# A graph layer whose gathers run on GpSimd: single-row loads by SP and ScalarE in place of fifteen of them, one more pair of columns by TensorE, and a new order on VectorE

## The chip, the cores and the metric

One core of a Trainium2 chip runs the kernel. The metric is the device time in microseconds (us). Three runs of the kernel before took 925.61, 925.93 and 926.59 us; the median is 925.93. The profiled execution took 924.65 us, its span is 922.8 us.

## The reference

x has 6250 nodes of 96 features, edge_attr has 100,000 edges of 96 features, and the edges come sorted by dst.

```
ea   = edge_attr @ W_edge.T + b_edge
msg  = relu(x[src] + ea)
aggr = segment_sum(msg, dst, 6250)
h    = relu(((1 + eps) * x + aggr) @ W1.T + b1)
out  = layernorm(x + h @ W2.T + b2)
```

## The kernel before

The edges are cut into 98 chunks. A full chunk has 1024 edges: 128 partitions with 8 columns (edges 8p to 8p + 7 of the chunk on partition p). The last chunk has 112 partitions with 6 columns. Six slots hold the inputs of six chunks. Nodes are worked on in 49 tiles of 128 (the last has 106).

Each engine has its own program, and they meet at semaphores:

- **SP** loads sources (load_src), targets and edge attributes (load_rest) of a chunk into its slot. In the loop at L278 it waits, for chunk t, until the gathers of chunk t - 6 have landed, loads the sources, waits for the transposes and the index work of chunk t - 6, and loads the rest.
- **GpSimd** fetches x[src]: one indirect DMA (L302) for each column of a chunk, that is 128 rows of 96 floats. It waits only for the sources and for the add of chunk t - 6, which frees the slot.
- **Pairs.** In 32 chunks (3, 6, 9, ... 96) the last two columns are not gathered by GpSimd. TensorE multiplies one-hot masks with x, which is split into three bf16 pieces (L755, 49 node tiles x 2 columns = 98 matmuls for a pair). VectorE takes the indices (take_side, L496), TensorE spreads them over partitions (widen_side, L741), VectorE subtracts the row number (offset_side, L501), makes the masks (make_hots, L512) and sums the pieces (join_side, L518). The work of one pair is spread over the steps since the pair before, half of a step's share behind the transposes, half behind the projection.
- **TensorE**, step t: transpose the attributes of chunk t (L720); widen the next indices where a pair begins; one-hot sums; projection (L733); in even steps the first node matmul (L774); one-hot sums; the window of chunk t - 1, a scatter-add by a one-hot matmul (L765); the second node matmul (L781).
- **ScalarE**, step t: square root for a tile's norm, the two copies of the transposes to SBUF (L343), the two relus of chunk t - 1 (L352), the store of a finished tile (L371), the relu of a node tile (L359).
- **VectorE**, step t: a register load (L606), take_side, dst_rel and onehot of chunk t (L557, L563), norm, masks, the adds of chunk t (L534), offset_side, masks, join_side, the addition of the window of chunk t - 1 to the sums (L570), the residual and statistics of a tile.

The order on each queue is written out by hand; one_window(t) is the step of each engine. Before the steps, x is loaded, transposed and split, until about 42 us. GpSimd begins its gathers at once.

Of the kernel before, what the change touches and what calls it, by code (L numbers as in the profile page):

```python
# [6 lines left out]
I32 = mybir.dt.int32  # L7
# [9 lines left out]
W = 96  # L17
SLOTS = 6
TAKEN = 2
PAIRS = 32  # L20
PIECES = 3
BATCH = 7
LN_EPS = 1e-5


def build_gnn(nc, x, src, dst, edge_attr, w_edge, b_edge, eps, w1, b1, w2, b2, out):
# [37 lines left out]
    for i, c in enumerate(paired):  # L64
# [3 lines left out]
        for n in range(parts):  # L68
            (after_project if n % 2 else after_turn)[begin + n // 2] = (i, cut[n], cut[n + 1])

    def shape_of(t):

        return (PL, KL) if t == LAST else (P, K)

    def pooled(t):

        return KL if t == LAST else (K - TAKEN if t in pair_of else K)

    def uses(t):

# [20 lines left out]
    def tile_rows(j):  # L101

        return P if j < XT else XREST

    def summed_by(j):

        return min(2 * j + 3, CHUNKS)

    with ExitStack() as ctx:
        def sb(name, shape, dt=F32):  # L110
            return ctx.enter_context(nc.sbuf_tensor(name, shape, dt))
# [4 lines left out]
        def sem(name):  # L116
            return ctx.enter_context(nc.semaphore(name))
# [2 lines left out]
        dst_idx = [sb(f"dst_idx{s}", [P, K], I32) for s in range(SLOTS)]  # L120
        attr = [sb(f"attr{s}", [P, K, F]) for s in range(SLOTS)]
        x_src = sb("x_src", [P, SLOTS, K, F])
        side_f = sb("side_f", [P, TAKEN])
        side_off = [sb(f"side_off{m}", [P, TAKEN, P], I16) for m in range(2)]
        hots = sb("hots", [P, TILES, TAKEN, P], BF16)
# [61 lines left out]
        attr_loaded = [sem(f"attr_loaded{s}") for s in range(SLOTS)]  # L187
        gathered = [sem(f"gathered{s}") for s in range(SLOTS)]
        last_gathered = sem("last_gathered")
        rows_loaded = [sem(f"rows_loaded{j}") for j in range(3)]  # L190
# [3 lines left out]
        eps_loaded = sem("eps_loaded")  # L194
        stored = [sem(f"stored{m}") for m in range(2)]

        iotas_made = sem("iotas_made")
# [20 lines left out]
        copied = sem("copied")  # L218
        projected = sem("projected")
        added = sem("added")  # L220
        relued = sem("relued")
        dst_taken = sem("dst_taken")
        rel_made = sem("rel_made")
# [25 lines left out]
        @block.sync  # L249
        def _(sp):  # L250
            def load_src(t):

                s, (pc, kc) = t % SLOTS, shape_of(t)
                sp.dma_start(src_idx[s][0:pc, 0:kc],
                             src[bass.ds(t * CHUNK, pc * kc)].rearrange("(p k) -> p k", k=kc)
                             ).then_inc(src_loaded[s], 16)

            def load_rest(t):

                s, (pc, kc) = t % SLOTS, shape_of(t)  # L260
# [3 lines left out]
                sp.dma_start(attr[s][0:pc, 0:kc, :],  # L264
                             edge_attr[bass.ds(t * CHUNK, pc * kc), :].rearrange("(p k) f -> p k f", k=kc)
                             ).then_inc(attr_loaded[s], 16)

            load_src(0)
# [4 lines left out]
            load_rest(1)  # L273
            for j in range(PARTS):
                sp.wait_ge(x_loaded[j], 16)
            for t in range(2, SLOTS):
                load_rest(t)
            for t in range(SLOTS, CHUNKS):  # L278
# [7 lines left out]
                load_rest(t)  # L286

        @block.gpsimd
        def _(pool):
# [18 lines left out]
        def _(act):  # L308
# [53 lines left out]
            def root(j):  # L362
                n, m = tile_rows(j), j % 2
                act.wait_ge(mean_ready, j + 1)
                nc.scalar.activation(std[m][0:n, :], mean_var[m][0:n, 1:2], ACT.Sqrt, bias=ln_eps[0:n, 0:1]  # L365
                                     ).then_inc(std_ready, 1)

            def store(j):
                n, m = tile_rows(j), j % 2
                act.wait_ge(y_ready, j + 1)  # L370
                act.dma_start(out[j * P:j * P + n, :], y[m][0:n, :]).then_inc(stored[m], 16)  # L371

            def one_window(t):
                j, before = node_of(t), node_of(t - 1)
                if t == CHUNKS:
                    before = None
                if before is not None:
                    root(before)
                if t < CHUNKS:
                    copy_half(t, 0)  # L380
                    copy_half(t, 1)
                if t >= 1:
                    relu_half(t - 1, 0)
                    relu_half(t - 1, 1)
                if before is not None:
                    store(before)
                if j is not None:
                    hidden(j)
                if t >= LAST:
                    root(j)  # L390
                    store(j)

            def all_windows(t):
                if t < CHUNKS:
                    copy_half(t, 0)
                    copy_half(t, 1)
                if t >= 1:
                    relu_half(t - 1, 0)
                    relu_half(t - 1, 1)

            def node_pass(j):
                hidden(j)
# [22 lines left out]
        def _(dve):  # L425
# [103 lines left out]
            def add_half(t, h):  # L529

                pc, kc = shape_of(t)
                k0, k1 = h * HALF, min(kc, h * HALF + HALF)
                dve.wait_ge(projected, 2 * t + h + 1)
                nc.vector.tensor_tensor(msg[t % 2][0:pc, k0:k1, :],  # L534
                                        ep[h][0:pc, 0:(k1 - k0) * F].rearrange("p (k f) -> p k f", f=F),
                                        x_src[0:pc, t % SLOTS, k0:k1, :], ALU.add).then_inc(added, 1)
# [64 lines left out]
            def one_window(t):  # L601

                j, before = node_of(t), node_of(t - 1)
                begun = begun_at(t)
                if t >= 1:
                    node = dve.value_load(chunk_base_i[0:1, t - 1:t], min_val=0, max_val=TAIL)  # L606
                if begun is not None:
                    take_side(begun)
                if t < CHUNKS:
                    take_dst(t, chunk_base[:, t:t + 1], dst_rel[t % 2])  # L610
                    if t >= 2:
                        dve.wait_ge(window_summed, t - 1)
# [23 lines left out]
                if t == LAST:  # L636
                    add_chunk(t, 1)

            def all_windows(t):

                begun = begun_at(t)
                if begun is not None:
                    take_side(begun)
                if t in after_project:
                    make_hots(after_project[t])
                if t < CHUNKS:
                    add_chunk(t, NB)
                if begun is not None:
# [228 lines left out]
```

## Time and profile before

| what | value |
|---|---|
| median of three runs | 925.93 us (925.61 to 926.59) |
| profiled execution | 924.65 us, span 922.8 us |
| PE busy | 831.8 us (90%) |
| POOL (GpSimd) busy | 683.8 us (74%) |
| DVE (VectorE) busy | 601.5 us (65%) |
| ACT (ScalarE) busy | 223.7 us (24%) |
| gathers by GpSimd | 718, mean 951 ns |
| chain that ended last | POOL 46%, PE 31%, issue 16%, DVE 4% |
| DMA packets | 79,388; 81.23 MB |

Busy time leaves out what a queue does itself: register loads, semaphores, the issue of DMAs. The 16% of issue in the chain lie mostly between two gathers on GpSimd. PE's busy time runs beside that of the other engines; a high share alone does not say that it sets the end. In the rows, PE means matmuls and PEld weight loads; a name with a q (SPq, ACTq, DVEq) is the queue of the engine, where DMAs and register work are issued. The last number of a group of matmuls includes the time in which the last of them drains, so that groups overlap by some 0.16 us; from start to start is what a group takes.

### The profile page before, as it was taken

What the parts mean: (1) busy time and instruction counts of PE and PEld (TensorE: products, weight loads), DVE (VectorE), ACT (ScalarE), POOL (GpSimd) and SP (SyncE); (2) the same over time, 40 slices, a digit from 0 to 9 for tenths busy, and PEclk for the clock granted to TensorE, in tenths of its full rate; (3) what the DMA queues carried; (4) which work ended last, traced back from release to release, by engine and by line L of the source; (5) the groups of instructions that cost most, each with busy time, mean ns of one, the idle gap of its engine ahead of it and who ended that gap; (6) DMA issues with size and microseconds to landing.
All of it is one profiled execution on the core that took longest, in us unless ns stands there. A gap on an engine that the chain in (4) does not pass through costs nothing.

```text
span 922.8 us, 21040 instructions
## 1 busy us (share of the span) xinstructions
PE 831.8 (90%) x7362; PEld 739.7 (80%) x7362; DVE 601.5 (65%) x2489; ACT 223.7 (24%) x505; POOL 683.8 (74%) x726
## 2 busy tenths in 40 slices
PE   1499999999999999999998999999999999989984
PEld 1388889888888888988887887777888877878873
DVE  6956666767766666776665666665665666666642
ACT  1313222222221222222221222122222121222221
POOL 7777777777777777777777777777777777777771
PEclk9799999999999999999999999999999999999995
DMA  9233434333333333333333333333333333333210
GB/s 230 70 92 94 96 77 99 94 79 97 94 79 97 96 87 87 96 81 94 94 78 79 96 83 91 95 79 80 95 93 79 96 79 91 82 96 79 55 41 19
DMA packets 79388, 81.23 MB, mean 88 GB/s; under 512 B 55166, under 2 KB 55166, under 8 KB 79280
## 3 DMA queue, kind: packets, MB, share of 16 engines
q0 software_dynamic: 22976, 35.30, 17.9%
q1 hardware_dynamic: 42288, 39.22, 15.2%
q10 hardware_dynamic: 14016, 5.32, 2.4%
q8 instruction: 62, 1.02, 0.5%
q14 instruction: 46, 0.38, 0.1%
HBM read 77.37 MB, written 2.40 MB: 86 GB/s over the span
## 4 chain that ended last, share of the span: by engine, by line
POOL 46%; PE 31%; issue 16%; DVE 4%; DMA 1%; DVEq 1%; ACT 0%; POOLq 0%; ACTq 0%
POOL x_src L302 46%; PE side_ps L755 15%; PE ep L733 7%; PE win_ps L765 5%; PE tp L720 2%; DVE left L460 1%; DVE left L456 1%; DMA x_rows<-in_x 1%; PE win_ps L741 1%; PE node_ps L774 0%; DVE pieces L458 0%; DVEq L606 0%; DVE pieces L462 0%; PE node_ps L781 0%; DVE pieces L454 0%
## 5 line engine op out<-in xcount | busy, mean ns | idle before, releaser
L302 POOL DMA_INDIRECT x_src<-in_x,src_idx x718 | 683.1, 951 | 219.9 <-issue 217.6
L755 PE MATMUL side_ps<-pieces,hots 128*128 128x288 bf16 (+1 forms) x3136 | 417.0, 286 | 0.0
L755 PEld LDWEIGHTS side_ps<-pieces,hots 128*128 128x128 bf16 (+1 forms) x3136 | 307.2, 98 | 71.0 <-DVE hots L512 0.2
L512 DVE TENSOR_SCALAR hots<-side_off 128x256 bf16<-128x256 int16 (+1 forms) x1568 | 254.4, 249 | 1.1
L534 DVE TENSOR_TENSOR msg<-ep,x_src 128x384 f32<-128x384 f32 x196 | 103.1, 551 | 149.5 <-DMA x_src<-in_x,src_idx 116.4
L733 PE MATMUL ep<-w_edge_t,attr_t 97*128 97x96 f32 x1564 | 189.2, 274 | 4.6 <-ACT attr_t L343 4.6
L733 PEld LDWEIGHTS ep<-w_edge_t,attr_t 97*128 97x128 f32 x1564 | 184.5, 193 | 7.5 <-ACT attr_t L343 5.1
L343 ACT ACTIVATE attr_t<-tp 96x512 f32<-96x512 f32 x196 | 104.4, 581 | 322.7 <-PE tp L720 322.7
L765 PE MATMUL win_ps<-onehot,msg 128*96 128x96 f32 x1564 | 151.7, 251 | 26.1 <-DVE side_off L501 23.3
L765 PEld LDWEIGHTS win_ps<-onehot,msg 128*96 128x96 f32 x1564 | 145.7, 167 | 32.5 <-issue 27.5
L720 PE MATMUL tp<-ident,attr 128*96 128x128 f32 (+1 forms) x782 | 102.3, 274 | 4.0 <-issue 4.0
L563 DVE TENSOR_TENSOR onehot<-node_ps,dst_rel 128x768 f32<-128x768 f32 x98 | 93.6, 955 | 10.1
L352 ACT ACTIVATE msg<-msg 128x384 f32<-128x384 f32 x196 | 90.8, 515 | 1.1 <-DVE msg L534 1.1
L720 PEld LDWEIGHTS tp<-ident,attr 128*96 128x96 f32 (+1 forms) x782 | 86.7, 129 | 4.5 <-issue 4.4
L570 DVE TENSOR_TENSOR sums_t<-sums_t,win_ps 96x96 f32 x98 | 24.3, 248 | 91.0 <-PE win_ps L765 90.7
L365 ACT ACTIVATE std<-mean_var,ln_eps 128x1 f32<-128x1 f32 (+1 forms) x49 | 14.4, 294 | 213.7 <-DVE mean_var L588 201.3
L359 ACT ACTIVATE hid_t<-node_ps,b_col 96x128 f32<-96x128 f32 (+1 forms) x49 | 17.8, 362 | 135.2 <-PE node_ps L774 132.0
L557 DVE TENSOR_SCALAR dst_rel<-dst_idx,chunk_base 128x8 f32<-128x8 int32 x98 | 24.9, 254 | 28.8 <-issue 28.8
L741 PE MATMUL win_ps<-ident,side_f 128*128 128x128 f32 x64 | 13.2, 288 | 25.3 <-DVE side_f L496 25.3
L741 PEld LDWEIGHTS win_ps<-ident,side_f 128*128 128x128 f32 x64 | 6.2, 137 | 32.3 <-issue 25.9
L694 PE MATMUL tp<-ident,x_rows 128*96 128x128 f32 x48 | 10.2, 380 | 18.8 <-ACT sums_t L334 9.5
L518 DVE TENSOR_REDUCE x_src<-side_ps 128x192 f32<-128x576 f32 x32 | 24.0, 749 | 1.0 <-PE side_ps L755 0.3
(59 smaller groups left out, 202.8 us busy)
## 6 DMA issues: line engine op xcount, KB each, us to landing
attr<-in_edge_attr SPq DMA_DIRECT2D x97, 384.0 KB
x_src<-in_x,src_idx POOLq DMA_INDIRECT x718, 2.5
x_rows<-in_x ACTq DMA_DIRECT2D x4, 576.0 KB, 9.2
out<-y ACTq DMA_DIRECT2D x48, 48.0 KB
src_idx<-in_src SPq DMA_DIRECT2D x97, 4.0 KB
dst_idx<-in_dst SPq DMA_DIRECT2D x97, 4.0 KB
dst_rows<-in_dst ACTq DMA_DIRECT2D x1, 384.0 KB, 6.8
attr<-in_edge_attr SPq DMA_DIRECT2D x1, 252.0 KB
```

The source lines that it names most:

```text
L302: nc.gpsimd.indirect_dma_start(out=x_src[0:pc, s, k, :], out_offset=None, in_=x, in_offset=bass.IndirectOffsetOnAxis(ap=src_idx[s][0:pc, k ...
L343: nc.scalar.activation(attr_t[h][0:F, :].rearrange("f (k p) -> f k p", p=P)[:, 0:n, 0:pc], tp[h][0:F, :].rearrange("f (k p) -> f k p", p=P ...
L352: nc.scalar.activation(half, half, ACT.Relu).then_inc(relued, 1)
L512: nc.vector.tensor_scalar(hots[0:at, b, :, :], side_off[i % 2][0:at, :, :], float(P * b), None, ALU.is_equal).then_inc(hot_made, 1)
L534: nc.vector.tensor_tensor(msg[t % 2][0:pc, k0:k1, :], ep[h][0:pc, 0:(k1 - k0) * F].rearrange("p (k f) -> p k f", f=F), x_src[0:pc, t % SLO ...
L557: nc.vector.tensor_scalar(to[0:pc, 0:kc], dst_idx[t % SLOTS][0:pc, 0:kc], base[0:pc, :], None, ALU.subtract).then_inc(dst_taken, 1)
L563: nc.vector.tensor_tensor(onehot[m][0:pc, 0:kc, :], col_f[0:pc, 0:W].unsqueeze(1).to_broadcast([pc, kc, W]), dst_rel[m][0:pc, 0:kc].unsque ...
L720: last = nc.tensor.transpose(tp[h][0:F, c:c + pc], attr[t % SLOTS][0:pc, k, :], ident[0:pc, 0:pc])
L733: last = nc.tensor.matmul(ep[h][0:pc, n * F:n * F + F], attr_t[h][:, n * P:n * P + pc], w_edge_t[:], start=True, stop=True)
L741: last = nc.tensor.transpose(side_src[:, c * P:c * P + P], side_f[:, c:c + 1].to_broadcast([P, P]), ident[:])
L755: last = nc.tensor.matmul(side_ps[:, c, 0:PIECES * F], hots[0:at, b, c, :], pieces[0:at, b, :, :], start=(b == 0), stop=(b == XT))
L765: last = nc.tensor.matmul(win, msg[t % 2][0:pc, k, :], hot[0:pc, k, :], start=(k == 0), stop=(k == kc - 1))
```

## The change

- There are 33 pairs in place of 32, spread over chunks 3 to 92 in place of 3 to 96.
- In ten further chunks (9, 18, 29, 37, 46, 56, 65, 73, 82, 93) GpSimd gathers seven columns. SP loads the last one row by row, 128 DMAs of 384 bytes, each with an address from a register. It reads 16 indices at a time into registers, from a row of indices that it has loaded before, issues 48 rows ahead of its loop and 14 in each step of it.
- In five further chunks (20, 34, 51, 67, 84) ScalarE does the same, eight rows in each of steps 0 to 79, behind the store and ahead of the node relu.
- In those fifteen chunks VectorE adds the last column with an instruction of its own, and waits for it before the remaining three columns.
- VectorE makes the second half of the masks ahead of onehot, takes the indices of a pair one step earlier, and adds chunk t behind the window of chunk t - 1 (and ahead of the residual), where the add stood ahead of both.
- ScalarE does the square root behind the copies.
- The store of the last tile is split: 96 rows by ScalarE, 10 by SP.

The core of the diff:

```diff
-PAIRS = 32
+PAIRS = 33
+ROW_TILES = 10
+ROWS_FIRST = 48
+ROWS_EACH = 14
+ROWS_READ = 16
+ACT_TILES = 5
+ACT_ROWS = 8
...
-    FIRST_PAIR = 3
-    paired = [FIRST_PAIR + (i * (LAST - 1 - FIRST_PAIR)) // (PAIRS - 1) for i in range(PAIRS)]
+    FIRST_PAIR, LAST_PAIR = 3, LAST - 5
+    paired = [FIRST_PAIR + (i * (LAST_PAIR - FIRST_PAIR)) // (PAIRS - 1) for i in range(PAIRS)]
...
+            def load_rows(low, high):
+                for e in range(low, min(high, ROW_TILES * P)):
+                    q, p = e // P, e % P
+                    if p == 0:
+                        sp.wait_ge(row_src_loaded[q % 2], 16 * (q // 2 + 1))
+                        if q >= 2:
+                            sp.wait_ge(added, 2 * rowed[q - 2] + 2)
+                    if p % ROWS_READ == 0:
+                        _, rows[:] = nc.values_load_multi_w_load_instructions(
+                            row_src[q % 2][0:1, p:p + ROWS_READ], engines=[mybir.EngineType.SP],
+                            min_val=0, max_val=N - 1,
+                            skip_runtime_bounds_check_because="every source is a row of x")
+                    sp.dma_start(x_row[q % 2][p:p + 1, :], x[bass.ds(rows[p % ROWS_READ], 1), :]
+                                 ).then_inc(row_loaded[q % 2], 16)
...
+            load_rows(0, ROWS_FIRST)
             for t in range(SLOTS, CHUNKS):
...
                 load_rest(t)
+                load_rows(ROWS_FIRST + u * ROWS_EACH, ROWS_FIRST + u * ROWS_EACH + ROWS_EACH)
+            sp.wait_ge(y_ready, TILES)
+            sp.dma_start(out[XT * P + SPREAD:N, :], y[XT % 2][SPREAD:XREST, :]).then_inc(end_stored, 16)
...
+            def load_rows(t):
+                q, p = t * ACT_ROWS // P, t * ACT_ROWS % P
+                if q < ACT_TILES:
...
+                    for r in range(ACT_ROWS):
+                        act.dma_start(x_act[q % 2][p + r:p + r + 1, :], x[bass.ds(rows[r], 1), :]
+                                      ).then_inc(act_loaded[q % 2], 16)
...
-                if before is not None:
-                    root(before)
                 if t < CHUNKS:
                     copy_half(t, 0)
                     copy_half(t, 1)
+                if before is not None:
+                    root(before)
...
                 if before is not None:
                     store(before)
+                load_rows(t)
                 if j is not None:
                     hidden(j)
...
+                if h == 1 and (t in row_tile_of or t in act_tile_of):
+                    k1 = K - 1
...
+                    nc.vector.tensor_tensor(msg[t % 2][:, k1, :], ep[h][:, (k1 - k0) * F:HALF * F], column[:],
+                                            ALU.add).then_inc(row_added, 1)
...
-                if begun is not None:
-                    take_side(begun)
+                if t in after_project:
+                    make_hots(after_project[t])
...
-                if t in after_project:
-                    make_hots(after_project[t])
-                if t < LAST:
-                    add_chunk(t, 1)
+                if begun_at(t + 1) is not None:
+                    take_side(begun_at(t + 1))
...
                     add_window(node)
+                if t < CHUNKS:
+                    add_chunk(t, 1)
                 if j is not None:
                     residual(j)
```

## Rows read from the trace of the kernel before

**Rows 1.** The gathers by their line: duration min/median/max ns, first and last start; landing.
```profile
L302 POOL DMA_INDIRECT x_src<-in_x,src_idx x718: 922/944/1595, 2.8 to 903.4; - x180
...
DMA to landing us min/median/max: 2.4/2.5/2.5
```
**Rows 2.** Chain of work, 300 to 500 us: start, us, what.
```profile
338.61 0.95 POOL x_src L302
```
**Rows 3.** Waits of engines: total us, times, longest.
```profile
ACT attr_t L343 <- PE tp L720: 322.7, 52, 13.9
...
DVE msg L534 <- DMA x_src<-in_x,src_idx: 116.4, 43, 4.5
...
PE win_ps L741 <- DVE side_f L496: 25.3, 32, 4.9
```
**Rows 4.** PE in order of time, 101 to 112 us: start, us, what.
```profile
101.91 0.39 PE L781 MATMUL node_ps<-w_t,hid_t 97*128 97x96 f32 x2
102.14 1.04 PE L720 MATMUL tp<-ident,attr 128*96 128x128 f32 x8
103.01 2.12 PE L755 MATMUL side_ps<-pieces,hots 128*128 128x288 bf16 x16
104.97 1.92 PE L733 MATMUL ep<-w_edge_t,attr_t 97*128 97x96 f32 x16
106.75 2.13 PE L755 MATMUL side_ps<-pieces,hots 128*128 128x288 bf16 x16
108.72 1.52 PE L765 MATMUL win_ps<-onehot,msg 128*96 128x96 f32 x16
110.08 1.04 PE L720 MATMUL tp<-ident,attr 128*96 128x128 f32 x8
111.43 0.41 PE L741 MATMUL win_ps<-ident,side_f 128*128 128x128 f32 x2 [0.31 <-DVE side_f L496]
111.67 2.12 PE L755 MATMUL side_ps<-pieces,hots 128*128 128x288 bf16 x16
```
**Rows 5.** ScalarE's queue in order of time, about 17 us.
```profile
17.41 0.31 ACTq L326 DMA_DIRECT2D w_edge_t<-in_L_gnn_b_edge  x1
17.75 0.27 ACTq L327 DMA_DIRECT2D w_t<-in_L_gnn_b  x1
```
**Rows 6.** Register work on VectorE's queue, by its lines L606 and L570.
```profile
L606 DVEq TENSOR_LOAD <-chunk_base_i x98: 298/304/317, 49.6 to 909.9; - x98
L606 DVEq FUSED_REGOPS  x98: 183/183/183, 49.9 to 910.2; - x98
...
L570 DVEq FUSED_REGOPS  x98: 52/52/52, 59.4 to 913.3; - x98
```
**Rows 7.** SP's queue in order of time, one step at 121 us.
```profile
121.18 0.33 SPq L261 DMA_DIRECT2D dst_idx<-in_dst  x1
...
122.03 0.42 SPq L254 DMA_DIRECT2D src_idx<-in_src  x1
```
**Rows 8.** Waits of SP's queue: total us, times, longest.
```profile
SPq L254 <- DMA x_src<-in_x,src_idx: 438.5, 60, 9.3
```
**Rows 9.** ScalarE's queue in order of time, a store of step 7.
```profile
105.61 0.37 ACTq L371 DMA_DIRECT2D out<-y  x1
```
**Rows 10.** All engines in order of time, the end.
```profile
911.03 2.24 PE L765 MATMUL win_ps<-onehot,msg 112*96 112x96 f32 x12 [2.77 <-ACT msg L352]
...
917.22 0.49 ACTq L371 DMA_DIRECT2D out<-y  x1
```
**Rows 11.** The queues of SP and ScalarE in order of time, 3 us.
```profile
3.36 2.86 SPq L254 DMA_DIRECT2D src_idx<-in_src  x5
...
2.93 7.55 ACTq L315 DMA_DIRECT2D x_rows<-in_x  x4
```
**Rows 12.** DMA queues of the page: packets, MB, share of 16 engines.
```profile
q0 software_dynamic: 22976, 35.30, 17.9%
...
q10 hardware_dynamic: 14016, 5.32, 2.4%
```

More of the change, by code:

```diff
@@ L69, in build_gnn @@
             (after_project if n % 2 else after_turn)[begin + n // 2] = (i, cut[n], cut[n + 1])
+    rowed = []
+    for q in range(ROW_TILES):
+        c = SLOTS + (P * (q + 1) - ROWS_FIRST) // ROWS_EACH - 2
+        while c in pair_of:
+            c += 1
+        rowed.append(c)
+    row_tile_of = {t: q for q, t in enumerate(rowed)}
+    assert len(row_tile_of) == ROW_TILES and max(rowed) < LAST
+    act_rowed = []
+    for q in range(ACT_TILES):
+        c = P * (q + 1) // ACT_ROWS + 2
+        while c in pair_of or c in row_tile_of:
+            c += 1
+        act_rowed.append(c)
+    act_tile_of = {t: q for q, t in enumerate(act_rowed)}
+    assert len(act_tile_of) == ACT_TILES and max(act_rowed) < LAST and P % ACT_ROWS == 0
     def shape_of(t):
@@ L122, in build_gnn @@
         x_src = sb("x_src", [P, SLOTS, K, F])
+        row_src = [sb(f"row_src{m}", [1, P], I32) for m in range(2)]
+        x_row = [sb(f"x_row{m}", [P, F]) for m in range(2)]
+        act_src = sb("act_src", [1, ACT_TILES, P], I32)
+        x_act = [sb(f"x_act{m}", [P, F]) for m in range(2)]
         side_f = sb("side_f", [P, TAKEN])
@@ L189, in build_gnn @@
         last_gathered = sem("last_gathered")
+        row_src_loaded = [sem(f"row_src_loaded{m}") for m in range(2)]
+        row_loaded = [sem(f"row_loaded{m}") for m in range(2)]
+        act_src_loaded = [sem(f"act_src_loaded{q}") for q in range(ACT_TILES)]
+        act_loaded = [sem(f"act_loaded{m}") for m in range(2)]
         rows_loaded = [sem(f"rows_loaded{j}") for j in range(3)]
@@ L266, in load_rest, with load_row_src @@
                              ).then_inc(attr_loaded[s], 16)
+            def load_row_src(q):
+                first = rowed[q] * CHUNK + K - 1
+                with nc.allow_non_contiguous_dma(reason="a column of a chunk's sources as one row"):
+                    sp.dma_start(row_src[q % 2][:],
+                                 src[first:rowed[q] * CHUNK + CHUNK:K].rearrange("(a e) -> a e", a=1)
+                                 ).then_inc(row_src_loaded[q % 2], 16)
+            rows = []
+            def load_rows(low, high):
[12 more added lines that the diff above has]
+                                 ).then_inc(row_loaded[q % 2], 16)
+                    if p == P - 1 and q + 2 < ROW_TILES:
+                        load_row_src(q + 2)
             load_src(0)
@@ L273, in _ @@
             load_rest(1)
+            for q in range(2):
+                load_row_src(q)
             for j in range(PARTS):
@@ L277, in _ @@
                 load_rest(t)
+            for q in range(ACT_TILES):
+                first = act_rowed[q] * CHUNK + K - 1
+                with nc.allow_non_contiguous_dma(reason="a column of a chunk's sources as one row"):
+                    sp.dma_start(act_src[:, q, :],
+                                 src[first:act_rowed[q] * CHUNK + CHUNK:K].rearrange("(a e) -> a e", a=1)
+                                 ).then_inc(act_src_loaded[q], 16)
+            load_rows(0, ROWS_FIRST)
             for t in range(SLOTS, CHUNKS):
@@ L533, in add_half @@
                 dve.wait_ge(projected, 2 * t + h + 1)
+                if h == 1 and (t in row_tile_of or t in act_tile_of):
+                    k1 = K - 1
+                    if t in row_tile_of:
+                        column = x_row[row_tile_of[t] % 2]
+                        dve.wait_ge(row_loaded[row_tile_of[t] % 2], 16 * P * (row_tile_of[t] // 2 + 1))
+                    else:
+                        column = x_act[act_tile_of[t] % 2]
+                        dve.wait_ge(act_loaded[act_tile_of[t] % 2], 16 * P * (act_tile_of[t] // 2 + 1))
+                    nc.vector.tensor_tensor(msg[t % 2][:, k1, :], ep[h][:, (k1 - k0) * F:HALF * F], column[:],
+                                            ALU.add).then_inc(row_added, 1)
+                    dve.wait_ge(row_added, sum(1 for u in range(t + 1) if u in row_tile_of or u in act_tile_of))
                 nc.vector.tensor_tensor(msg[t % 2][0:pc, k0:k1, :],
@@ L635, in one_window @@
                     norm(j)
-                if t == LAST:
-                    add_chunk(t, 1)
             def all_windows(t):
                 begun = begun_at(t)
-                if begun is not None:
-                    take_side(begun)
                 if t in after_project:
                     make_hots(after_project[t])
+                if begun_at(t + 1) is not None:
+                    take_side(begun_at(t + 1))
                 if t < CHUNKS:
```

20 lines of the change are left out of this document (18 added, 2 removed).

## The prediction

> **What bounds the kernel now.** I read the page's busy table first, then the chain, then the waits, then steps in order of time. GpSimd issues 718 gathers; they start at 2.8 and the last at 903.4 us [rows 1], so one costs (903.4 - 2.8) / 717 = 1.256 us, and the waits name hardly a gather that waited for data. GpSimd runs free, and its count sets the end. But not alone: the chain stands on TensorE up to some 338 us and enters GpSimd's gathers at 338.61 [rows 2]. TensorE starts late (42.7 us, behind the x preparation) and needs 338 us to make up that lag; after that VectorE waits for gathers, 116.4 us in 43 waits [rows 3]. So two clocks run side by side: GpSimd's count, and TensorE's sum of steps from 42.7 us.
>
> A TensorE step without extras [rows 4], read from start to start: transposes 102.14 to 103.01 (0.87), one-hot sums 1.96, projection 1.78, one-hot sums 1.97, window 1.36; 7.94, of which 16 one-hot matmuls take 1.96, so 0.1225 each. A node matmul is 0.23 (101.91 to 102.14), two per even step. A widening is 0.24 (111.43 to 111.67), with idle time ahead of it, which over all 32 is 25.3 us [rows 3].
>
> **The gathers.** Before, 98 chunks: 97 x 8 + 6 - 64 = 718. After: 66 go by pairs, 10 by the row tiles of SP, 5 by those of ScalarE: 782 - 66 - 15 = 701. 17 x 1.256 = 21.4 us; the last gather starts at 882.1. This is the main term if nobody holds GpSimd up.
>
> **TensorE.** A pair costs 49 x 2 x 0.1225 = 12.0 us. Now 33 of them, all done by the end of step 91 (the last paired chunk is 92, not 96). Sum to the start of step 93: 42.7, plus 93 steps x 4.01 (0.87 + 1.78 + 1.36) = 373, plus 396 for pairs, plus 45 x 0.45 = 20 for nodes, plus 8 for widenings, plus 1 for the first step: 841 us. Gathers up to chunk 92 are 744 - 66 - 14 = 664, done at 2.8 + 664 x 1.256 = 836.8. So TensorE stays the later one nearly up to chunk 92. Then its steps are only 4.2 us while a chunk's gathers take 8.8 to 10; it must be in step 97 by the landing of chunk 96's gathers. That is 882.1 - 6 x 1.256 + 2.5 [rows 1] = 877.1; TensorE could be ready at 841 + 4 x 4.2 + 3 = 861. Its reserve is 16 us, 0.17 per step. The extra pair costs nothing while that reserve stands, 12 us if it is gone. The sum holds that the idle time ahead of the widenings goes, since the indices are now taken a step earlier and ahead of the add; if it stays, 25 us are more than the reserve, and the end is 9 later.
>
> **VectorE's new order.** The add of chunk t now stands behind the window sum, so a late gather no longer holds one-hots, indices and offsets back; that takes away the waits behind gathers, off the path as soon as the last chunks are bound by gathers. Its price: the one-hot mask of step t now comes after the add (1.0 us) and half of the masks (1.35). From the window's end: 0.6 for the window add, 1.0, 0.5 of register load, 1.4, 0.4, 0.96: 4.8 us into the step, where the node matmul, which waits for that mask, stands at 0.87 + 1.96 + 1.78 = 4.6. A stall of 0.2 to 0.5 in 45 even steps, 9 to 22; I take 12, inside the reserve.
>
> **SP's rows.** 1,280 DMAs, 14 a step, one load of 16 registers per 16 rows. The nearest rows are ScalarE's one-row loads of 96 floats, which issue in 0.27 to 0.31, 0.34 apart [rows 5]. A register address adds an operation of 0.05 (the window's address, L570) up to 0.18 (behind a loaded value) [rows 6]. Bounds of a row: 0.32 and, with the extra of a busy other queue (below, 0.24), 0.79. I take 0.43. SP's regular three issues come to 1.3 us a step (121.18 to 122.45 [rows 7]), 1.4 with the gap behind them, the register load to about 0.5 (from 0.30 for one value [rows 6]; if it went value by value, 16 x 0.30 = 4.8, up to 4.2 a step, and SP would bind at once). The fifteen loads of an index row and the second part of the last store are one issue each, 6 us in the whole run, in the same cover. A step of SP: 1.4 + 0.5 + 14 x 0.43 = 7.9, against 8.6 to 9.2 of its neighbours. SP waits 438.5 us for gathers now [rows 8]; that idle time is the cover. When the cover is gone SP no longer loads the sources six chunks ahead and GpSimd starves: first rows end near 45 us, 88 steps, then four chunks of gathers and a tail (55): 45 + 88 x s + 55 reaches 897 at s = 9.06, so at r = 0.51 us a row. Each 0.01 above adds 12 us.
>
> **ScalarE's rows.** 640 DMAs in steps 0 to 79, eight a step, so 0.5 + 8 x 0.45 = 4.1 us, between the store and the node's relu. The store now goes at 3.5 us into an odd step (105.61 against 102.14 [rows 4, 9]) and will go near 5.6, as its norm comes behind the masks. From 5.9 to the latest moment of the next copies (projection at 7.94 + 0.4 + 2.8, less 0.6: 10.5) there are 4.6 us; the rows fit up to 0.52 each. In even steps copies and relus end at 3.7, rows at 7.8, the relu at 8.2, where TensorE wants it at 8.15: stalls of 0 to 0.25 us in 40 steps, up to 10 in all; I take 2, which the reserve still holds beside the 12.
>
> **The tail.** Last gather at 903.4, last window at 911.03: 7.6 us, because the last chunk's add stood behind the residual and norm of the tile before. In the new order the add follows its landing (882.1 + 2.5 = 884.6), then 1.3 of residual beside it, norm, store and relu: window at 887.7, so 5.6. Gain 2.0. The last store goes in two parts now: issue at 917.22, span end 922.8 [rows 10], 5.6 us for 106 rows of 384 B; a gather lands in 2.5. Gain 0 to 3.1, I take 2.5.
>
> **The sum** against the profiled execution: 922.8 - 21.4 - 2.0 - 2.5 = 896.9 of span; execution 924.65, so 1.85 lies around it: 898.7. The median of the runs is 1.28 above the profiled one: **900 us**. Its own range is 893 to 906.
>
> **Rivals.**
> SP falls behind (a row over 0.51 us). Mechanism and price as above: r = 0.55 gives 45 + 88 x 9.6 + 55 = 945, r = 0.60 over 1,000. For it: while ScalarE issued its large x loads, SP's five index loads stood 0.57 apart (2.86 for five) against an issue of 0.33 to 0.42 alone [rows 7, 11], so 0.24 can be lost per issue to the other queue. If 8 of 14 rows lose it, s = 9.8 and the time 960. Against it: the x loads have some 1,500 pieces each, a row one. Chance 0.14. This is the one that ends on the other side.
> The Trainium skill, Perfetto Trace Analysis, section on the HWDGE instruction's lifecycle, says that a DMA issue holds the descriptor generator for itself and that another sequencer waits for the lock. By that rule the bursts of SP and ScalarE hinder each other, which is this rival's path; the 0.57 against 0.33 [rows 7, 11] agrees in kind.
>
> ScalarE holds TensorE (a row over 0.52). An odd step loses 8 x (a - 0.52), an even one about as much: a = 0.6 costs 0.64 us in 80 steps, 51 less the 4 left of the reserve, about 947; a = 0.54 costs 13 less 4, about 909. For it: only 4.6 us of room. Against: 322.7 us of idle time ahead of its copies [rows 3]. Chance 0.11, half of it under 924.
>
> TensorE binds: stalls by the late mask and the late node relu at their upper ends, 22 + 10, or widenings still waiting, against a reserve of 16: 16 us later at the upper ends; 903 to 916, say 910. Chance 0.10.
>
> One DMA engine binds. ScalarE's queue q10 has 14,016 packets [rows 12]; counted over its DMAs (a piece per row of a tile, and a semaphore write per engine used) that comes out only if a one-row load is one piece and one semaphore write, so all rows use one engine. A gather's cost is 17.9% x 16 x 922.8 / 718 = 3.7 us of engine, 0.23 for each of 16 [rows 12]; at that price 22 rows take 5.1 us a step beside 0.36 x 8.9 = 3.2 of the present: 8.3 of 8.9, so it fits, and at 0.3 a row it would add 0.9 a step, 960. Chance 0.03. No effect (the rows don't replace gathers, 924 to 928): 0.02.
>
> **How the numbers follow.** Forecast 0.60. Under 924: 0.60 + 0.10 + 0.05 of the ScalarE case = 0.75. Within 0.2% (1.9 us, what a measurement of this kernel can tell): 0.04. Slower 0.21. The range 893 to 935 leaves 0.03 below and 0.17 above.
>
> **What would show it.** 701 gathers still 1.25 us apart, last start near 882; SP's row issues 0.40 to 0.46 apart and SP still waiting for gathers; no side_f wait at the widening; TensorE busy near 97% up to about 855 us, then falling; the chain on TensorE to there and on GpSimd after; the last window 5.6 us behind the last gather. I am wrong if GpSimd waits for source indices (SP late), if the projection waits for ScalarE's copies by more than 0.2 us a step, or if gathers drift beyond 1.26 apart.

## The result, and the profile after

The changed kernel took 913.52 us, the median of four runs (911.93 to 917.30), against 925.77 us for the kernel before beside it. The ratio is 0.9874, 95% interval 0.9849 to 0.9900. The change gains 12.3 us where the forecast was 25.8. The profiled execution took 911.93 us, and its span is 910.0 us, 13.1 longer than the 896.9 of the sum.

The page of the changed kernel: the busy times, the chain of waits by engine, two of the DMA queues (packets, MB, share of 16 engines), and the group of the gathers (busy and mean ns of one, idle time before it).

```profile
span 910.0 us, 27255 instructions
...
PE 848.2 (93%) x7462; PEld 759.3 (83%) x7462; DVE 600.6 (66%) x2556; ACT 229.5 (25%) x505; POOL 678.4 (75%) x709
...
q0 software_dynamic: 22432, 34.46, 18.1%
...
q10 hardware_dynamic: 15300, 5.56, 2.6%
...
PE 77%; POOL 10%; issue 5%; DVE 5%; ACTq 1%; DMA 1%; ACT 0%; DVEq 0%; POOLq 0%
...
L387 POOL DMA_INDIRECT x_src<-in_x,src_idx x701 | 677.7, 967 | 214.7 <-issue 210.1
```

The gathers by their line (duration min/median/max ns, first and last start):

```profile
L387 POOL DMA_INDIRECT x_src<-in_x,src_idx x701: 918/944/2247, 2.7 to 892.9; - x176
...
DMA to landing us min/median/max: 2.4/2.4/2.5
```

Against [rows 1] the count fell from 718 to 701 as forecast, and a median gather is still 944 ns. The mean, though, is 967 ns, and the longest 2247 in place of 1595. The pace is (892.9 - 2.7) / 700 = 1.272 us where the forecast kept 1.256. The last gather starts at 892.9 and not at 882.1: these 10.8 us are most of the 13.1.

The waits of the engines (total us, times, longest), for [rows 3]:

```profile
POOL x_src L387 <- issue: 210.1, 689, 0.3
...
DVE msg L646 <- DMA x_src<-in_x,src_idx: 19.9, 9, 4.1
...
PE win_ps L851 <- DVE side_f L597: 5.0, 1, 5.0
...
POOL x_src L387 <- DMA src_idx<-in_src: 3.1, 7, 1.3
```

The missing time is in no row of waits: GpSimd hardly waits for its sources, and "issue" is the usual 0.30 us between two gathers. It lies inside the gathers' own durations. The widening's wait fell from 25.3 us to a single one of 5.0.

The windows by stage (length; busy of PE, PEld, DVE, ACT, POOL; clock, DMA share, GB/s):

```profile
60.00:838.00 778.00, 777.06 (x7004) 697.05 (x7003) 536.22 (x2357) 201.32 (x449) 591.13 (x612) 1.00 0.37 91
838.00:910.00 72.00, 42.34 (x275) 39.57 (x273) 21.37 (x61) 15.73 (x36) 42.41 (x45) 0.73 0.18 40
```

TensorE works without a gap and at full granted clock up to 838 us. Then it waits for the gathers: step 93 starts at 848.8 us where TensorE's own sum said 841, and in the last 72 us it is busy for 42, at a mean granted clock of 0.73. The chain of waits gives TensorE 77%, and passes to the gathers at 765 us (start, us, what):

```profile
764.89 0.47 DVE msg L646
...
765.48 0.94 POOL x_src L387
```

This link is a coincidence in time. The gather at 765.48 is the first of chunk 84, and its slot needed the add of chunk 78, which had ended at 729.7; the add shown is that of chunk 82. In the whole trace no gather starts more than 0.32 us behind the end of the one before. So nothing that GpSimd waits for sets its pace, and its own row of gathers, from 2.7 to 892.9 us, sets the end. The 77% do not say that TensorE did.

SP's and ScalarE's row loads by their lines, with the loads of 16 and of 8 registers:

```profile
L334 SPq FUSED_REGOPS  x1280: 37/37/47, 27.3 to 814.6; - x183
L334 SPq MOVE x_row<-in_x x1280: 29/29/38, 27.4 to 814.7; - x183
L334 SPq DMA_DIRECT2D x_row<-in_x x1280: 224/228/322, 27.5 to 814.8; - x183
...
L330 SPq TENSOR_LOAD <-row_src x80: 1134/1228/1462, 25.8 to 805.3; - x80
...
L469 ACTq DMA_DIRECT2D x_act<-in_x x640: 234/235/551, 45.7 to 739.0; - x160
...
L465 ACTq TENSOR_LOAD <-act_src x80: 567/724/917, 44.9 to 735.1; - x80
```

And in order of time, a burst of each at 400 us:

```profile
401.05 5.67 SPq L334 DMA_DIRECT2D x_row<-in_x  x14
...
408.23 3.20 ACTq L469 DMA_DIRECT2D x_act<-in_x  x8
```

SP's fourteen rows take 5.67 us, so they stand (5.67 - 0.23) / 13 = 0.42 apart (0.43 forecast); ScalarE's eight take 3.20 + 0.72 = 3.9 (4.1 forecast). SP's wait for gathers fell from the 438.5 us of [rows 8] to this:

```profile
SPq L297 <- DMA x_src<-in_x,src_idx: 22.7, 3, 8.8
...
SPq L371 <- DMA out<-y: 1.8, 1, 1.8
```

**Where a long gather comes from.** All engines of the changed kernel in order of time, at three places (start, us, what; lines of PE and the queues left out):

```profile
386.64 1.71 DVE L613 TENSOR_SCALAR hots<-side_off 128x256 bf16<-128x256 int16 x12
...
386.99 2.18 POOL L387 DMA_INDIRECT x_src<-in_x,src_idx  x1 [0.30 <-issue]
...
389.47 0.94 POOL L387 DMA_INDIRECT x_src<-in_x,src_idx  x1 [0.30 <-issue]
...
322.83 1.30 DVE L613 TENSOR_SCALAR hots<-side_off 128x256 bf16<-128x256 int16 x9
323.33 1.61 POOL L387 DMA_INDIRECT x_src<-in_x,src_idx  x1 [0.30 <-issue]
...
773.03 1.47 POOL L387 DMA_INDIRECT x_src<-in_x,src_idx  x1 [0.30 <-issue]
773.21 1.16 DVE L613 TENSOR_SCALAR hots<-side_off 128x256 bf16<-128x256 int16 x8
```

At 386.64 VectorE makes twelve masks in a row and ends at 388.35; the gather that began at 386.99 ends at 389.17, 0.82 us behind. At 322.83 nine masks end at 324.13 and the gather at 324.94, 0.81 behind. At 773.21 eight masks end at 774.37 and the gather at 774.50, 0.13 behind. Counted over the records past 60 us, the trace has 24 gathers longer than 1.05 us, and all that gathers take beyond 0.95 us each sums to 13.3; in the trace of before it is 4 gathers and 3.1 us. Every one of the 28 has such a run of masks beside it, from 0.50 us before to 0.38 us after its start, and ends 0.81 to 0.82 or 0.12 to 0.14 us behind the run's last mask. From this came the theory: a run of masks (L512 before, L613 after) holds GpSimd up in the midst of a gather.

### The profile page after: what moved, and what is told of

It is laid out like the page before. It is cut to its first block, busy times and chain, and to the rows that moved or that the text cites. A ratio compares the mean times of both kernels' runs of the same rounds, so it can differ in the third digit from the quotient of the medians.

```text
span 910.0 us, 27255 instructions
## 1 busy us (share of the span) xinstructions
PE 848.2 (93%) x7462; PEld 759.3 (83%) x7462; DVE 600.6 (66%) x2556; ACT 229.5 (25%) x505; POOL 678.4 (75%) x709
## 4 chain that ended last, share of the span: by engine, by line
PE 77%; POOL 10%; issue 5%; DVE 5%; ACTq 1%; DMA 1%; ACT 0%; DVEq 0%; POOLq 0%
PE side_ps L865 38%; PE ep L843 16%; PE win_ps L875 12%; POOL x_src L387 10%; PE tp L830 8%; PE node_ps L884 1%; PE node_ps L891 1%; ACTq L469 1%; PE win_ps L851 1%; DVE left L561 1%; DVE left L557 1%; DMA x_rows<-in_x 1%; DVE pieces L559 0%; DVE hots L613 0%; DVE pieces L563 0%
## 5 line engine op out<-in xcount | busy, mean ns | idle before, releaser
L865 PE MATMUL side_ps<-pieces,hots 128*128 128x288 bf16 (+1 forms) x3234 | 428.0, 287 | 0.3 <-DVE hots L613 0.3
L865 PEld LDWEIGHTS side_ps<-pieces,hots 128*128 128x128 bf16 (+1 forms) x3234 | 316.9, 98 | 74.5 <-DVE hots L613 0.5
L613 DVE TENSOR_SCALAR hots<-side_off 128x256 bf16<-128x256 int16 (+1 forms) x1617 | 257.9, 247 | 26.8 <-PE side_ps L865 24.6
L843 PE MATMUL ep<-w_edge_t,attr_t 97*128 97x96 f32 x1564 | 194.3, 278 | 18.6 <-DVE msg L646 17.8
L875 PE MATMUL win_ps<-onehot,msg 128*96 128x96 f32 x1564 | 155.4, 255 | 2.7 <-ACT msg L437 2.7
L875 PEld LDWEIGHTS win_ps<-onehot,msg 128*96 128x96 f32 x1564 | 150.7, 171 | 5.2 <-ACT msg L437 2.9
L646 DVE TENSOR_TENSOR msg<-ep,x_src 128x384 f32<-128x384 f32 x196 | 99.1, 539 | 23.9 <-DMA x_src<-in_x,src_idx 19.9
L804 PEld LDWEIGHTS tp<-ident,x_rows 128*96 128x96 f32 x48 | 7.0, 170 | 23.0 <-ACT sums_t L419 13.4
L884 PE MATMUL node_ps<-sums_t,w_t 96*96 96x128 f32 (+1 forms) x98 | 19.9, 285 | 0.9 <-DVE sums_t L682 0.9
```

Source lines behind the costliest of these rows:

```text
L613: nc.vector.tensor_scalar(hots[0:at, b, :, :], side_off[i % 2][0:at, :, :], float(P * b), None, ALU.is_equal).then_inc(hot_made, 1)
L646: nc.vector.tensor_tensor(msg[t % 2][0:pc, k0:k1, :], ep[h][0:pc, 0:(k1 - k0) * F].rearrange("p (k f) -> p k f", f=F), x_src[0:pc, t % SLO ...
L843: last = nc.tensor.matmul(ep[h][0:pc, n * F:n * F + F], attr_t[h][:, n * P:n * P + pc], w_edge_t[:], start=True, stop=True)
L865: last = nc.tensor.matmul(side_ps[:, c, 0:PIECES * F], hots[0:at, b, c, :], pieces[0:at, b, :, :], start=(b == 0), stop=(b == XT))
L875: last = nc.tensor.matmul(win, msg[t % 2][0:pc, k, :], hot[0:pc, k, :], start=(k == 0), stop=(k == kc - 1))
L884: nc.tensor.matmul(hid[:, 0:n], w1_t[:], sums_t[:, j * P:j * P + n], start=True, stop=True).then_inc(hid_done, 1)
```

## The experiments

"Long" gathers below are those of more than 1.05 us, and "extra" is what all gathers together take beyond 0.95 us each, both counted past 60 us in the profiled execution, so each count is from one execution of a kernel. The kernel before beside them took 926.00 us in the first four experiments, 927.11 with the next four, 925.89 with the last two.

**The orders without rows, and SP's rows alone.** The rival to the masks was the traffic of 22 row loads per step. Both sizes are set to zero, or ScalarE's alone:

```diff
-ROW_TILES = 10
+ROW_TILES = 0
-ACT_TILES = 5
+ACT_TILES = 0
```

> The changed kernel without any single-row load (no row tiles of SP or ScalarE; 716 gathers; 33 pairs, the new orders and the split store stay). In the changed kernel the gathers' mean rose from 951 to 967 ns, which put the last gather 10.8 us later than forecast. Theory M (masks): all of its 24 long gathers after 60 us begin inside or just ahead of a run of masks on VectorE and end 0.81 or 0.12 us behind that run's end, so the masks hold GpSimd up, and what raised their number is VectorE's new order. It expects the mean to stay near 967 here, 15 or more long gathers, last gather at 2.7 + 715 x 1.272 = 912, time 931. Rival T (traffic): the 1,920 row loads disturb the gathers. It expects a mean near 951, at most 5 long gathers, last gather at 901, time 920.

> The changed kernel with SP's rows but without ScalarE's (706 gathers). Theory M: mean 967 as before, last gather at 2.7 + 705 x 1.272 = 899.5, time 918.5; ScalarE's five chunks then are worth their 5 gathers, 6.4 us. Rival T: part of the disturbance goes with ScalarE's 640 loads (most of it, if it is the two queues together): mean 951 to 962, time 908 to 915, so ScalarE's rows bring 2 us or less or even cost.

Measured: 931.97 us (931.03 to 933.49), ratio 1.0064 [1.0047, 1.0081], and 918.62 (918.49 to 918.78), ratio 0.9924 [0.9908, 0.9941]. The gathers without any rows:

```profile
L385 POOL DMA_INDIRECT x_src<-in_x,src_idx x716: 923/945/2195, 2.7 to 914.0; - x179
```

Without one row load there are still 23 long gathers, 15.1 us extra, and a mean of 970 ns. With SP's rows alone there are 20, the mean is 967 ns and the last gather starts at 899.5, where the theory had 967 and 899.5. The traffic of the rows is out as the cause. What is left of the change (the two orders, the extra pair and the split store, with two gathers fewer) made the kernel slower by 0.6%. SP's ten columns then bring 931.97 - 918.62 = 13.4 us (12.6 at 1.256 each), and ScalarE's five 918.62 - 913.52 = 5.1 (6.3 at that price; the 913.52 is from the comparison with before at 925.77). The rows do what was forecast.

**The old orders with the rows.** The orders of VectorE and ScalarE as before; the rows, the 33 pairs and the split store stay:

```diff
+                if begun is not None:
+                    take_side(begun)
...
+                if t in after_project:
+                    make_hots(after_project[t])
+                if t < LAST:
+                    add_chunk(t, 1)
...
-                if t < CHUNKS:
-                    add_chunk(t, 1)
```

> The changed kernel with the orders of before on VectorE (indices taken in the pair's own step, masks behind the one-hot, add ahead of the window) and on ScalarE (root ahead of the copies); rows, 33 pairs and split store stay, 701 gathers. Theory M: mean near 951, at most 6 long gathers, so last gather near 882 if nothing else holds GpSimd, but TensorE's idle time ahead of the widenings (25 us) is back and its sum exceeds the gathers': chain on TensorE, time 905 to 912. Rival T: mean 967, last gather at 893 or later, time 914 to 925.

Measured: 908.19 us (907.75 to 908.48), ratio 0.9811 [0.9794, 0.9827], 5.3 us faster than the changed kernel. The chain by engine, and a wait:

```profile
PE 88%; DVE 6%; issue 3%; DVEq 1%; DMA 1%; ACT 1%; ACTq 0%
```

```profile
PE win_ps L853 <- DVE side_f L597: 24.7, 32, 5.0
```

Nine long gathers, 5.9 us extra, the last start at 886.4. That is more than the six and the 882 expected, but far from the 24 of the changed kernel: the new orders raise their number. But the widening waits its 25 us again and the chain is TensorE's, 88%. As the kernel stands, the new orders cost more through GpSimd than they give TensorE.

**Pauses between the masks.** The test of the mechanism itself: before every third mask of a run VectorE waits until the mask before it is made. The work and its order stay.

```diff
                 for b in range(low, high):
+                    if b > low and (b - low) % 3 == 0:
+                        dve.wait_ge(hot_made, i * TILES + b)
```

> The changed kernel in which VectorE, ahead of every third mask of a run, waits until the mask before is finished, which leaves a pause of some 0.1 us in which no mask runs (four to five pauses a step, 0.5 us; VectorE is idle for 34% of the span). Theory M: GpSimd gets in at a pause, long gathers (over 1.05 us after 60 us) fall from 24 to 4 or fewer, mean near 948, last gather 882 to 885, time 901 to 905. Rival T: nothing changes for the gathers, mean 967, time 912 to 917, or slower by what the pauses cost.

Measured: 901.04 us (900.91 to 901.76), ratio 0.9733 [0.9717, 0.9749]. The page, the gathers by their line, and the place at 386 us in order of time:

```profile
span 899.6 us, 27255 instructions
...
PE 843.5 (94%) x7462; PEld 751.1 (83%) x7462; DVE 644.7 (72%) x2556; ACT 229.5 (26%) x505; POOL 667.8 (74%) x709
```

```profile
L387 POOL DMA_INDIRECT x_src<-in_x,src_idx x701: 922/945/1288, 2.7 to 882.3; - x176
```

```profile
386.94 2.49 DVE L615 TENSOR_SCALAR hots<-side_off 128x256 bf16<-128x256 int16 x12 [0.53 <-PE side_ps L867]
387.15 0.96 POOL L387 DMA_INDIRECT x_src<-in_x,src_idx  x1 [0.30 <-issue]
...
388.42 0.96 POOL L387 DMA_INDIRECT x_src<-in_x,src_idx  x1 [0.30 <-issue]
```

The same twelve masks, at the same place, now take 2.49 us in place of 1.71, and the two gathers beside them 0.96 each. One long gather is left, 1.8 us extra, and the last gather starts at 882.3; the forecast was 882.1. VectorE pays 44 us of busy time (600.6 to 644.7) and the kernel is 12.5 us faster. TensorE pays too: its step 92 starts at 846.9 in place of 838.6, which the reserve still covers. Nothing but the pauses was changed, and they take away the long gathers and the missing 10.6 us: this shows that the runs of masks held the gathers up.

**The last store in one piece, with pauses.**

```diff
-    SPREAD = XREST - XREST % 16
+    SPREAD = XREST
...
-            sp.dma_start(out[XT * P + SPREAD:N, :], y[XT % 2][SPREAD:XREST, :]).then_inc(end_stored, 16)
```

> The kernel with pauses between the masks (901.04 us) with the last store in one piece from ScalarE again, as before the change. In the changed kernel the time from the last store's issue to the span's end was 5.5 us, before 5.6, where 2.5 us of gain were forecast. Theory: the end behind the store is not the store's length; the split is worth 0 to 0.5 us: 901.0 to 901.6. Rival (the forecast's term): 2 to 3 us slower, 903 to 904.

Measured: 900.23 us (899.76 to 900.62), ratio 0.9714 [0.9700, 0.9727], the best version of the study. Its page and its last store, and then those of the changed kernel, which has its last window as well:

```profile
span 897.6 us, 27253 instructions
```

```profile
892.19 0.27 ACTq L452 DMA_DIRECT2D out<-y  x1
```

```profile
898.33 2.24 PE L875 MATMUL win_ps<-onehot,msg 112*96 112x96 f32 x12 [2.69 <-ACT msg L437]
...
904.51 0.31 SPq L369 DMA_DIRECT2D out<-y  x1
904.51 0.35 ACTq L456 DMA_DIRECT2D out<-y  x1
```

From the last store's issue to the end are 897.6 - 892.19 = 5.4 us for 106 rows in one store, and 910.0 - 904.51 = 5.5 for 96 and 10 in two. The split brings nothing. The time of 900.23 lies 0.8 below the 901.04 with the split, outside the 901.0 to 901.6 expected; its last gather starts at 880.6 in place of 882.3, which is more than that.

**The kernel before, with pauses.**

```diff
                 for b in range(low, high):
+                    if b > low and (b - low) % 3 == 0:
+                        dve.wait_ge(hot_made, i * TILES + b)
```

> The kernel before with the pause ahead of every third mask and nothing else. Its trace has 4 long gathers after 60 us, 3.1 us above the usual length in all. Theory M (a run of masks without a pause holds GpSimd up, wherever it occurs): the long gathers go, mean 951 to 948, 1.5 to 3 us faster, 923 to 924.5. If the gain of the pauses had another cause than the long gathers (masks made at a better time), it would show here too as 10 us or so, or not at all with the long gathers gone.

Measured: 922.45 us (921.37 to 923.03), ratio 0.9951 [0.9937, 0.9964]. No long gather is left and the last one starts at 901.5 instead of 903.4. The medians differ by 927.11 - 922.45 = 4.7 us where 1.5 to 3 were expected, the profiled executions by 1.7 and their last gathers by 1.9; what makes up the rest is not shown. The kernel before thus lost little to its masks, and its pace of 1.256 was close to the undisturbed one. From here the change, with pauses on either side, is worth 0.9951 x 926.0 - 901.04 = 20.4 us. The last gather comes 901.5 - 882.3 = 19.2 earlier: 17 gathers at this kernel's pace of (901.5 - 2.6) / 717 = 1.2537 are 21.3, and a pace still slower by 0.003 in the changed kernel takes 2.1 back.

**Only the masks moved back.** The second half of a step's masks behind onehot and norm, the rest as changed:

```diff
-                if t in after_project:
-                    make_hots(after_project[t])
...
                     norm(before)
+                if t in after_project:
+                    make_hots(after_project[t])
```

> The changed kernel with one edit of VectorE's order undone: the second half of the masks stands behind the one-hot and the norm again, while the add stays at the end of the step and the indices are taken a step early. In the changed kernel 14 of 24 long gathers lie in runs right behind the add's two instructions. Theory M1 (what stands right ahead of a run decides whether GpSimd gets in): runs are behind the one-hot, the norm, the indices or the offsets now; long gathers fall from 24 to 12 or fewer, last gather 885 to 889, time 904 to 909. Rival M2 (any run does, once VectorE goes by TensorE's clock and the runs meet every position against the gathers): 18 to 26 long gathers, time 911 to 916.

Measured: 913.99 us (911.36 to 923.65), ratio 0.9896 [0.9847, 0.9944]; 16 long gathers, 12.1 us extra. The count lies between the 12 of the one theory and the 18 of the other, and the time spreads over 12 us. This does not cure it.

**Only the add moved back.** The add of chunk t ahead of the window, the rest as changed:

```diff
+                if t < LAST:
+                    add_chunk(t, 1)
                 if begun_at(t + 1) is not None:
                     take_side(begun_at(t + 1))
...
-                if t < CHUNKS:
+                if t == LAST:
                     add_chunk(t, 1)
```

> The changed kernel with the add of chunk t ahead of the window again (as before the change); masks ahead of the one-hot, indices a step early, rows, 33 pairs and split store stay. Long gathers so far: 24 in the changed kernel, 16 with the masks alone put back, 9 with all orders put back, 4 before. Theory A (the add's place decides): 4 to 11 long gathers, last gather 884 to 887, and since the widening's wait stays away, time 901 to 906. Rival C (no single edit decides; how often a gather meets a run in a way that it loses varies with any shift of the order): 12 to 26 long gathers, time 908 to 916. If VectorE waiting for gathers at the add holds masks back, TensorE sets the end: 905 to 912 with few long gathers.

Measured: 904.16 us (902.45 to 906.01), ratio 0.9764 [0.9741, 0.9788]; ten long gathers, 5.7 us extra, last start 885.2. Of the moves tried, the add's is the one that more than doubles the long gathers. By the medians it costs 913.52 - 904.16 = 9.4 us as long as the masks go in runs; the last gathers of the profiled executions lie 892.9 - 885.2 = 7.7 apart.

**The old orders with pauses.** What the new orders are worth once the masks leave GpSimd alone: the old orders above, with the pause lines.

> All orders of before on VectorE and ScalarE, rows, 33 pairs, split store, and the pauses between masks. It was 908.19 us without pauses, with the chain on TensorE for 88% and 24.7 us of TensorE's waits for the indices. Theory: with few long gathers left to remove (9), and TensorE as the bound, pauses bring little: 905 to 909. The new orders then are worth some 5 to 8 us once the masks leave GpSimd alone (901.04 against this run). Rival: the new orders are worth nothing by themselves, and this run comes to 900 to 902 too.

Measured: 910.61 us (909.74 to 911.42), ratio 0.9834 [0.9817, 0.9852]. The gathers by their line, and a wait:

```profile
L387 POOL DMA_INDIRECT x_src<-in_x,src_idx x701: 922/944/1293, 2.7 to 880.8; - x176
```

```profile
PE win_ps L855 <- DVE side_f L597: 24.4, 33, 4.7
```

No long gather is left and the last one starts at 880.8, but TensorE sets the end by the widening's wait. So the pauses do not help here: the time is 910.61 - 908.19 = 2.4 us above the same orders without them, outside the 905 to 909 expected. Against 901.04 the new orders are worth 910.61 - 901.04 = 9.6 us. The forecast had put this edit at 9: "if it stays, 25 us are more than the reserve, and the end is 9 later".

In the three kernels that were run both without and with the pauses the long gathers fell from 24 to 1, from 4 to 0 and from 9 to 0.

**One column more by SP, with pauses.**

```diff
-ROW_TILES = 10
+ROW_TILES = 11
-ROWS_EACH = 14
+ROWS_EACH = 15
```

> The kernel with pauses (901.04 us) with an eleventh row tile on SP and 15 rows a step in place of 14: 700 gathers. If the gathers set its end, 1.25 us faster, 899.8. If SP's step (14 rows of 0.41, 1.23 us per 16 register values, 1.4 for three loads: 8.2 us, now 8.7) comes to the chunk's 8.8, GpSimd begins to wait for sources and it is slower, 903 to 910. If TensorE sets the end (its last step began 5 us ahead of need in the pauses' kernel), no change.

Measured: 924.94 us (921.67 to 931.28), ratio 0.9986 [0.9966, 1.0006]. Waits of its engines (total us, times, longest), and SP in order of time:

```profile
DVE side_f L597 <- DMA src_idx<-in_src: 61.5, 20, 6.6
...
POOL x_src L387 <- DMA src_idx<-in_src: 18.3, 21, 2.7
```

```profile
402.03 7.70 SPq L334 DMA_DIRECT2D x_row<-in_x  x15
409.83 0.37 SPq L297 DMA_DIRECT2D src_idx<-in_src  x1
410.29 0.38 SPq L304 DMA_DIRECT2D dst_idx<-in_dst  x1
410.73 0.42 SPq L307 DMA_DIRECT2D attr<-in_edge_attr  x1
411.33 0.70 SPq L334 DMA_DIRECT2D x_row<-in_x  x2
```

SP needs 9.3 us from one burst to the next here (402.03 to 411.33), 9.2 in the mean, and never waits for a gather. It is late, GpSimd starves for sources and VectorE for the indices of the pairs, and one column's worth of gain turns into 24 us of loss. This is the first rival's mechanism, one row per step beyond the change, and dearer than expected. It also shows how thin the cover was: SP's work in a step of the changed kernel is 14 x 0.41 + 1.08 (its register loads, 1.228 x 14 / 16) + 1.4 = 8.2 us against a mean step of 8.7. That leaves out the gaps around the register load and the reload of the index row every 128 rows. In the trace of the changed kernel SP waits for gathers in only three steps, so its queue was already nearly full.

## Why the prediction was wrong

The direction was right, and so was what sets the end: the gathers, fifteen fewer by the rows and two by the extra pair. None of the five rivals came. The time lies near the 910 of the rival in which TensorE binds, but not by its cause: TensorE was 2 us late at step 92, inside its reserve of 16. What failed is the constant pace of the gathers, and with it the forecast missed by 13 us in two terms of its sum.

**The gathers.** The step that failed is "17 x 1.256 = 21.4 us; the last gather starts at 882.1. This is the main term if nobody holds GpSimd up." Somebody did: VectorE, with its runs of masks. The pace of before was taken over though [rows 1] had a maximum of 1595 beside a median of 944, and the change moved those masks and what stands around them. The measured pace is 1.272 us in place of 1.256, and the term came out 10.8 us smaller than forecast. The last section's condition, "or if gathers drift beyond 1.26 apart", named this way of failing, but no rival had its price. With the pauses the term comes out as forecast, 882.3.

**The store.** "Gain 0 to 3.1, I take 2.5" measured 0.1 in the changed kernel (5.5 us behind the last store's issue against 5.6), and 0 in the comparison of the split and the single store. The second part, ten rows, has landed 1.8 us after the end of its issue by SP's row above, so landing does not fill the 5.5. In the traces ScalarE is past its wait for the last store 2.29 us behind the issue before, and 2.26 in the changed kernel; the other 3.2 to 3.3 us come after the store. The comparison of 5.6 us with a gather's 2.5 mistook what follows the store for its transfer. The two misses make 10.8 + 2.4 = 13.2, and the tail below gave 0.2 back: 13.0, against the 13.1 by which the span is longer.

**TensorE.** The sum of its steps gave the start of step 93 at 841, so step 92 at about 836.5; it starts at 838.6. The 12 us of stalls by the late mask did not appear: TensorE is busy for 777.06 of 778 us. This step was wrong in size and hidden by the reserve. That the widening's wait goes was right, and its worth too, shown with pauses. The opening's reading of [rows 2], that the end passes from TensorE to the gathers at 338 us, was not: that gather is the first of chunk 36 and needed the add of chunk 30, done at 305.0, while the add ahead of it is that of chunk 34. GpSimd waited for nobody there either. No term of the sum rests on it.

**SP and ScalarE.** A row took 0.41 to 0.42 (0.43 forecast), ScalarE's eight 3.9 (4.1). The register load of 16 was taken at 0.5 us and measures 1.23, which brings SP's step from 7.9 to 8.2. Queue q10 rose by 1,284 packets for 640 loads, so a row is one piece and one semaphore write, as counted. The extra time per issue behind the other queue, on which the rival's 960 rested, did not show: 228 ns at the median, 322 at most, and 447 of the 1,280 issues overlap one of ScalarE's, with the same median as the rest. By the Trainium skill's rule on the held descriptor generator (Perfetto Trace Analysis, on the HWDGE lifecycle) the bursts would hinder each other; these medians show no such wait. ScalarE's maximum of 551 against its median of 235 is no sign of one either: its issues above 300 ns are the first of each of the 80 bursts, and 12 of them have no issue of SP beside them.

**The tail.** From the last gather to the last window are 898.33 - 892.90 = 5.4 us (5.6 forecast, 7.6 before).

What stays open: the extra of 13.3 us in gathers is 10.2 more than before's 3.1, and the pace lost 10.8; that matches. But in 189 gathers of either kernel a run of masks is under way 0.13 us behind the gather's start, and 2 of these were long before and 19 after. Why the same meeting mostly passes and sometimes does not, and why the add's new place makes it likelier, no run here tells. In 14 of the 24 the run stands right behind an add; moving only the masks away from it did not help. The spread fits an outcome left to small shifts: 911.93 to 917.30 in the changed kernel, 900.91 to 901.76 with pauses.

## What to carry to other kernels

When an engine sets the end by its count, look at the maximum and the mean of its instruction beside the median, and ask of every reordering of another engine whether it changes who meets whom; a mean pace is a property of both. Where VectorE sends many short operations without a gap between them while GpSimd gathers, a wait on its own semaphore every few operations can pay, 12.5 us here; where TensorE set the end it cost 2.4. A load that is taken from a queue with idle time is nearly free up to the edge of that time and then costs every step: 14 rows gained, 15 lost 24 us.

## What the runs showed of the hardware

VectorE's masks and GpSimd's gathers hold each other up, and not evenly. Where both meet, often one mask starts some 45 ns late (180 in place of 135 ns behind the one before, in 107 gathers of the changed kernel) and the gather keeps its 944 ns; in the 24 long cases no mask starts so late and the gather ends only behind the run of 8 to 13 masks, up to 1.3 us later than usual. That such a gather ends either 0.81 or 0.12 us behind the run suggests two places in a gather where it can be stopped. The Trainium skill, SBUF — State Buffer, in "SBUF: two separate sides", says that VectorE, in some of its modes, and GpSimd lock a common pair of ports for a whole instruction, while the other is fully blocked. By that rule a gather would wait for the one mask under way, and nine masks take 1.30 us; the traces agree that one blocks the other, and differ in that the wait lasts through many masks: with pauses ahead of every third mask it is gone. The same page's box on the trap in which VectorE blocks a DMA of GpSimd says that GpSimd then cannot write the transfer's descriptors; its section on the bandwidth intuition gives an end about 115 ns behind VectorE's end, and the 0.12 us of 16 of these 24 gathers agrees.

One load of registers costs 0.30 us for one value on VectorE's queue [rows 6], 0.72 for eight on ScalarE's and 1.23 for sixteen on SP's: some 0.06 us for each further value, if the queues cost the same.

From the issue of the last store to the end of the span are 5.4 to 5.6 us, whether it carries 106 rows, or 96 and 10 in parts.
